# A four-layer vision tower as one unrolled schedule, with its pieces in two groups half a layer apart

## The diff under test

One list of turns for all layers.

All four layers and what follows are walked as one list of turns, unrolled (no loops). A layer has a period of 18 turns. Pieces 0 and 1 are one group; pieces 2 and 3 run 9 turns behind. The feed-forward is done by a group of two, at turns 14 to 17 of its period, and each group of Gelus is followed by a preload of the other activation table, so twice a layer. `REST` starts for a group when it leaves the tower, and its pieces run 0, 3, 9 and 12 turns behind the first. The layer's vectors have two buffers. The query maps and the value maps of the next layer are made and placed at different turns. The merging of expert weights on GpSimd (`merge`) moves from the start of `REST` to the tower's last 32 turns.

```diff
-LAYER_SKEW = 2          # in build()
-REST_SKEW = 3
-TOWER_TURN_BEHIND = {17: 0, 18: 1, 19: 2, 21: 3, 23: 4, 24: 5}
+PERIOD, FORWARD_AT = 18, 14
+LAG, GROUP_LAG = (0, 2, 9, 11), (0, 0, 9, 9)
+CENTRE_TURN, VECTORS_TURN, QUERY_MAPS_TURN, VALUE_MAPS_TURN = 9, 10, 12, 21
+REST_LAG = ((0, 0, 0), (1, 2, 3), (9, 9, 9), (10, 11, 12))
...
+def attending(t, p):
+    i, n = divmod(t - LAG[p], PERIOD)
+    return (i, n) if 0 <= i < LAYERS and n < FORWARD_AT - 2 else None
+
+def forwarding(t, p):
+    i, n = divmod(t - GROUP_LAG[p], PERIOD)
+    return (i, n - FORWARD_AT) if 0 <= i < LAYERS and n >= FORWARD_AT else None
+
+def resting(t, p, steps):
+    for n in range(steps):
+        lag = REST_LAG[p][0 if n < 4 else 1 if n < 12 else 2]
+        if PERIOD * LAYERS + n + lag == t:
+            yield n
...
+def program(rest_steps):
+    turns = PERIOD * LAYERS + rest_steps + max(REST_LAG[-1])
+    ticks = GROUPS + len(CHAIN)
+    for tick in range(ticks):
+        yield "tick", tick
+        if tick >= GROUPS:
+            yield "turn", tick - GROUPS
+    for turn in range(ticks - GROUPS, turns):
+        yield "turn", turn
...
-        lvec = sb("lvec", [128, 7 + 128 + 64 + 3])
+        lvec = sb("lvec", [128, 2, 7 + 128 + 64 + 3])
...
# ScalarE
-            def layer_end(i):
-                act.wait_ge(fvec_ready, i + 1)
-                for p in range(PIECES):
+            def forward(i, n, p):
+                if n == 0:
+                    act.wait_ge(vec_ready, i + 1)
                     for half in range(HALVES):
                         act.wait_ge(hid_psum, TILES * i + 2 * p + half + 1)
                         nc.scalar.activation(PH[:, 2 * p + half, :], bank(p, half)[:, 0:N], ACT.Gelu,
-                                             bias=vec["b1"]).then_inc(hid_ready, 1)
-                nc.scalar.preload_act_table_set("natural_log_exp_and_others")
-                norm_all(3 + 2 * i, 2 * i + 3)
+                                             bias=vec(i, "b1")).then_inc(hid_ready, 1)
+                    if p % 2:
+                        nc.scalar.preload_act_table_set("natural_log_exp_and_others")
+                elif n == 2:
+                    act_square_tokens(act, p, 2 * i + 3)
+                elif n == 3:
+                    act_rstd(act, p, 3 + 2 * i, N)
...
# GpSimd
+            first_merge = PERIOD * LAYERS - FFN_LAYERS * EXPERTS
+            for kind, t in program(len(REST)):
+                if kind == "tick":
+                    embed_tick(t)
+                    continue
...
+                for p in range(PIECES):
+                    if attending(t, p):
+                        attend(*attending(t, p), p)
+                    if forwarding(t, p):
+                        forward(*forwarding(t, p), p)
+                    for step in resting(t, p, len(REST)):
+                        rest(step, p)
+                if layer_at(t, VECTORS_TURN) is not None:
+                    take_vectors(layer_at(t, VECTORS_TURN))
+                if first_merge <= t < first_merge + FFN_LAYERS * EXPERTS:
+                    merge(t - first_merge)
```

More of the change, by code:

```diff
@@ L97, in chain, with layer_at @@
                 yield p, step
[L100 to L121, removed]
+def attending(t, p):
[9 more added lines that the diff above has]
+            yield n
+def layer_at(t, turn):
+    i, n = divmod(t - turn, PERIOD)
+    return i + 1 if n == 0 and 0 <= i < LAYERS - 1 else None
+def program(rest_steps):
[7 more added lines that the diff above has]
+        yield "turn", turn
 def build(nc, d, out):
@@ L706, in pool_rot_pass, with vec @@
                 pool_rot_probs(pool, p, a, n - R_S1)
-        vec = {name: lvec[:, n:n + 1] for n, name in enumerate(["ga", "ba", "bo", "gf", "bf", "b2", "b1"])}
-        lw2, lw1 = lvec[:, 7:71], lvec[:, 71:199]
+        VECTORS = {name: n for n, name in enumerate(["ga", "ba", "gf", "bf", "b1", "bo", "b2"])}
+        def vec(i, name):
+            n = VECTORS[name]
+            return lvec[:, i % 2, n:n + 1]
+        lw2, lw1 = (lambda i: lvec[:, i % 2, 7:71]), (lambda i: lvec[:, i % 2, 71:199])
         egain, eshift, fgain, fshift = (evec[:, n:n + 1] for n in range(4))
@@ L769, in _ @@
             for dst, name in ((winw[:, 0:WIN_HEADS + 3, :], "win_w"), (winv, "win_v"), (rotw, "rot_w"), (roto, "rot_o"), (rotv, "rot_v"), (ffw, "ff_w"),
-                              (rw, "ff_r"), (topw, "top_w")):
+                              (rw, "ff_r"), (topw, "top_w"), (b2d, "top_b2")):
                 sp.dma_start(dst, d[name]).then_inc(w_late, 16)
-            with sp.Fori(1, LAYERS) as i:
-                sp.wait_ge(layer_used, 2 * i)
-                sp.dma_start(LW[:, :], d["layers"][bass.ds(i, 1)].rearrange("a p n -> (a p) n")).then_inc(w_layer, 16)
+            for i in range(1, LAYERS):
+                sp.wait_ge(ab_psum, 2 * i)
+                sp.wait_ge(vec_ready, i)
+                sp.dma_start(LW[:, :], d["layers"][i]).then_inc(w_layer, 16)
             for p in range(PIECES):
@@ L807, in embed_squares, with query_maps @@
                 last.then_inc(sq_psum, 1)
-            def layer_maps(i, first, second):
+            def query_maps(i, first, second):
                 pe.wait_ge(w_layer, 16 * i + 16)
-                pe.wait_ge(wa_step, W_EMBED + 2 * i + 2)
-                nc.tensor.matmul(first[:, 256:258], cen, LW[:, L_VEC + 2:L_VEC + 6:3], start=True, stop=True)
+                nc.tensor.matmul(first[:, 256:258], cen, LW[:, L_VEC + 5:L_VEC + 7], start=True, stop=True)
                 for h in range(HEADS):
@@ L816, in layer_maps, with value_maps @@
                     hp = h // 2
[L817 to L820, removed]
+                    at = 64 * hp
+                    last = nc.tensor.matmul((second if h % 2 else first)[:, at:at + 64],
+                                            LW[r, L_Q + 128 * hp:L_Q + 128 * hp + 128],
+                                            LW[r, L_K + 64 * hp:L_K + 64 * hp + 64], start=True, stop=True)
+                last.then_inc(ab_psum, 1)
+            def value_maps(i, first, second):
+                pe.wait_ge(wa_step, W_EMBED + 2 * i + 2)
+                for h in range(HEADS):
+                    r = rows(h % 2)
+                    hp = h // 2
+                    at = 128 + 64 * hp
+                    last = nc.tensor.matmul((second if h % 2 else first)[:, at:at + 64],
                                             LW[r, L_V + 128 * hp:L_V + 128 * hp + 128],
@@ L823, in layer_maps @@
                 last.then_inc(ab_psum, 1)
[L825 to L860, removed]
+            def attend(i, n, p):
+                if n in (0, 1):
+                    if n == 0:
+                        pe.wait_ge(h_ready[p], 2 * i + 1)
+                        pe.wait_ge(ab_ready, 8 * i + (4 if i else 8))
+                    for h in (2 * n, 2 * n + 1):
+                        pe_query(pe, p, i, h, AB[:, 0, h, :])
+                elif n == 2:
+                    pe.wait_ge(q_ready[p], 4 * i + 4)
+                    pe_values(pe, p, None)
+                elif n < 3 + PASS:
+                    if n == 3 + S0:
+                        pe.wait_ge(keys_ready[p], i + 1)
+                    if n == 3 + S1:
+                        pe.wait_ge(v_ready[p], i + 1)
+                    if n == 3 + PR:
+                        pe.wait_ge(ab_ready, 8 * i + 8)
+                    pe_pass(pe, p, i, n - 3, lambda h: AB[:, 1, h, :])
+                elif n == 4 + PASS:
+                    pe_variance(pe, p, 2 + 2 * i, N)
@@ L861, in layer_end @@
+            def forward(i, n, p):
+                if n == 0:
                     pe.wait_ge(h_ready[p], 2 * i + 2)
-                    if p == 0 and not last_layer:
-                        pe.wait_ge(ab_ready, 8 * i + 16)
+                    pe.wait_ge(vec_ready, i + 1)
                     for half in range(HALVES):
-                        nc.tensor.matmul(bank(p, half)[:, 0:N], lw1[rows(half), :], zv(p)[rows(half)], start=True,
+                        if half == 0 and p in (0, 2) and i < LAYERS - 1:
+                            pe.wait_ge(ab_ready, 8 * i + (12 if p == 0 else 16))
+                        nc.tensor.matmul(bank(p, half)[:, 0:N], lw1(i)[rows(half), :], zv(p)[rows(half)], start=True,
@@ L866, in layer_end @@
                                          stop=True).then_inc(hid_psum, 1)
-                for p in range(PIECES):
+                elif n == 1:
                     pe.wait_ge(hid_ready, TILES * i + 2 * p + 2)
                     for half in range(HALVES):
-                        last = nc.tensor.matmul(bank(p, 0)[rows(half), 0:N], lw2, PH[:, 2 * p + half, :], start=True,
+                        last = nc.tensor.matmul(bank(p, 0)[rows(half), 0:N], lw2(i), PH[:, 2 * p + half, :], start=True,
@@ L914, in embed_tick @@
                         pe_variance(pe, p, 1, N)
[L916 to L928, removed]
             def turned(p, w, w_swapped):
@@ L954, in turn_mask, with rest @@
```

(214 more changed lines are left out.)

98 lines of the change are left out of this document (36 added, 62 removed).

## The computation

```python
for i in range(DEPTH):                       # DEPTH 4, HEADS 4, DH 64, MLP 128
    h = _ln(x, attn_ln_g[i], attn_ln_b[i])
    q, k, v = jnp.split(h @ Wqkv[i], 3, axis=-1)
    ...
    a = jax.nn.softmax(jnp.einsum('bhqd,bhkd->bhqk', q, k) * scale, axis=-1)
    o = jnp.einsum('bhqk,bhkd->bhqd', a, v)
    ...
    x = x + o @ Wo[i] + bo[i]
    h = _ln(x, ff_ln_g[i], ff_ln_b[i])
    x = x + jax.nn.gelu(h @ W1[i] + b1[i], approximate=False) @ W2[i] + b2[i]
return _ln(x, ln_f_g, ln_f_b)
```

## Baseline

| what | value |
|---|---|
| median of 3 runs | 664.27 us (663.09 to 666.58) |
| the profiled execution, its own time | 664.58 us |
| span of its records | 662.5 us |
| busy: PE, weight loads, DVE, ACT, POOL | 585.1, 419.9, 334.3, 395.8, 185.3 us |
| mean granted TensorE clock | 0.936 |

### Profiler output for the unedited kernel

One profiled execution on the slowest core, in us unless ns is written; L12 is line 12 of the kernel. 1 busy time (PEld: TensorE's weight loads), 2 busy tenths in 40 slices (PEclk: granted clock), 3 DMA queues, 4 the chain that ended last, 5 costly groups with the idle time before them and its releaser, 6 DMA issues.

```text
span 662.5 us, 21240 instructions
## 1 busy us (share of the span) xinstructions
PE 585.1 (88%) x9214; PEld 419.9 (63%) x9214; DVE 334.3 (50%) x726; ACT 395.8 (60%) x900; POOL 185.3 (28%) x244
## 2 busy tenths in 40 slices
PE   6999979979988987986699999996988999899996
PEld 5666547737745764763487777665766767665553
DVE  4677544326425524633457745668655487554200
ACT  2789666586567568658837847742543534443664
POOL 9002232112212212224622100247643365420000
PEclk9999999899989989999959999987887988878899
DMA  8999261001000000000000001000000000000000
GB/s 327 422 424 421 78 258 33 2 0 32 3 0 30 0 0 1 3 1 1 1 2 4 2 3 35 2 2 3 3 3 2 3 3 4 3 2 1 1 18 18
DMA packets 7191, 35.67 MB, mean 54 GB/s; under 512 B 3138, under 2 KB 3522, under 8 KB 4802
## 3 DMA queue, kind: packets, MB, share of 16 engines
q1 hardware_dynamic: 7106, 34.42, 13.2%
HBM read 33.86 MB, written 0.56 MB: 52 GB/s over the span
## 4 chain that ended last, share of the span: by engine, by line
PE 63%; ACT 15%; DVE 11%; issue 4%; DMA 3%; POOL 2%; SPq 1%; ACTq 0%; DVEq 0%; POOLq 0%
PE banks L466 8%; PE banks L452 5%; PE banks L546 5%; PE banks L795 4%; PE banks L378 4%; PE banks L345 3%; PE banks L598 3%; DMA arena<-in_img 3%; PE banks L308 3%; PE banks L1084 3%; PE banks L432 2%; PE banks L1002 2%; PE banks L573 2%; PE banks L1071 2%; PE banks L562 2%
## 5 line engine op out<-in xcount | busy, mean ns | idle before, releaser
L426 POOL TENSOR_TENSOR ES<-ES,stats 98x272 f32<-98x272 f32 x48 | 33.2, 692 | 137.2 <-DVE stats L422 137.1
L1171 ACT ACTIVATE arena<-arena 128x3072 f32<-128x3072 f32 x16 | 44.2, 2765 | 19.7 <-DMA arena<-in_img 19.5
L460 ACT COPY arena<-banks 128x272 f32<-128x272 f32 x96 | 32.9, 388 | 36.6 <-PE banks L452 36.2
L1667 POOL TENSOR_TENSOR arena<-arena,NR 128x544 f32<-128x544 f32 x32 | 40.2, 1258 | 51.8 <-DVE NR L1446 51.7
L452 PEld LDWEIGHTS banks<-PH,VT 32*64 32x64 f32 x1536 | 41.7, 135 | 14.6 <-issue 12.2
L546 PE MATMUL banks<-Z,arena 64*128 64x272 f32 x256 | 47.6, 486 | 2.3 <-DVE NR L1446 1.8
L452 PE MATMUL banks<-PH,VT 32*64 32x68 f32 x1536 | 48.5, 228 | 0.9 <-ACT arena L460 0.9
L795 PE MATMUL banks<-arena,VT 128*64 128x256 f32 x384 | 46.6, 393 | 2.0 <-DMA arena<-in_img 1.9
L308 PE MATMUL banks<-SQ,consts 128*128 128x272 f32 (+1 forms) x112 | 37.5, 438 | 11.8 <-ACT SQ L317 8.5
L339 POOL TENSOR_SCALAR Z<-NR,lvec 128x272 f32<-128x272 f32 x32 | 21.2, 666 | 93.9 <-DVE NR L333 74.0
L345 PE MATMUL banks<-Z,AB 128*128 128x272 f32 x128 | 37.0, 410 | 5.6 <-POOL Z L339 4.5
(11 more groups left out here) (208 smaller groups left out, 1283.2 us busy)
## 6 DMA issues: line engine op xcount, KB each, us to landing
arena<-in_img SPq DMA_DIRECT2D x16, 1536.0 KB, 15.3
arena<-in_ff_r SPq DMA_DIRECT2D x1, 2064.0 KB, 11.1
LW<-in_layers SPq DMA_DIRECT2D x4, 483.5 KB, 3.5
arena<-in_rot_w SPq DMA_DIRECT2D x1, 1216.0 KB, 6.3
PH<-in_w_patch SPq DMA_DIRECT2D x1, 768.0 KB, 3.9
arena<-in_win_w SPq DMA_DIRECT2D x1, 704.0 KB, 4.0
out<-arena SPq DMA_DIRECT2D x8, 68.0 KB
arena<-in_top_w SPq DMA_DIRECT2D x1, 512.0 KB, 3.4
```

The lines of the kernel that those rows point to most:

```text
L426: nc.gpsimd.tensor_tensor(probs(p, half), probs(p, half), per_row(rc, p, half), ALU.mult).then_inc(probs_ready[p], 1)
L460: nc.scalar.copy(QO[:, p, j:IMG:4, :, :].rearrange("p s h t -> p s (h t)"), bank(p, j % 2)[:, 0:N].rearrange("p (s c) -> p s c", s=SETS)). ...
L1171: nc.scalar.activation(sqi[tick % SQ_RING], img[tick % RING], ACT.Square).then_inc(img_sq, 1)
L1667: nc.gpsimd.tensor_tensor(q, q, NR[:, p].rearrange("p k (i t) -> p k i t", t=T), ALU.add).then_inc(r_done[p], 1)
```

## On the chip

The edit cost 7.9% of the run time.

The changed kernel takes 715.1 us (median of 4 runs, 711.0 to 720.5) against 664.5 us before (663.1 to 666.6): a ratio of 1.0785, with a 95% interval of 1.073 to 1.0839. It is slower by about 50 us. The profile after is that of an execution of 718.8 us, the second longest of the four.

The account below looks back on a forecast made before the run. The prediction took the tower as bound by TensorE, but not tightly, with idle time where all four pieces end a layer together. It summed 664.3 - 16 + 8 = 656 us, range 640 to 669.

Parts of the forecast that it names:

- The change removes no matmul: TensorE over the whole kernel: the change fills idle time with the other two pieces' attention and takes away no matmul.
- A stall of about 3 us at each pair's Gelus: Twice a tower layer, the other pair's exponentials queue behind ScalarE's table loads and Gelus, about 4.2 us; estimated stall 3 us.
- Idle time of a layer from 8.3 to 6 us, -8 us over the tower: TensorE's idle time where pieces end a layer shrinks from 8.3 to 6 us; over four layers -8 us.
- -8 us at the tower's end: First pair already in the window stage while the second finishes the tower, cutting into 10.7 us idle: -8 us.
- +5 us for the first nine turns: Only two pieces fill the first nine turns, estimated at half a microsecond a turn: +5 us.
- +3 us for three thinner turns at the end: Last piece ends twelve turns behind the first instead of nine: three turns at 3 us, a third lost, +3 us.
- The rival named, eight Gelu stalls of the full 4.2 us, 669 us: Tower Gelus: 34 us of stalls replace about 33, start and end costs stay, window gain halves: 669 us; slower given 0.22.

## Looking back

### Why the prediction was wrong

The forecast was 656 us (640 to 669), faster; it became 715.1 us. **The cause is TensorE's granted clock.** The same 9214 matmul records cost 639.3 instead of 585.1 us of busy time, which is the whole difference of the spans (54.2 of 54.5 us), while TensorE's idle time stayed at 77 us. The mean clock fell from 0.936 to 0.853, so that TensorE ran at 1.2 instead of 2.4 GHz for about 211 instead of 85 us. It is the lags that do most of this: with the old distances of the pieces put back (and with them the turn of the value maps and layer 0's threading into the patch embedding) and the unrolling, the table loads and the merging kept, the kernel took 677.4 us, so that 37.7 of the 50.6 us lost were gone. And it is the clock through which they do it in the tower: with 72 matmuls added where TensorE waits, 37.4 us of work, the kernel got faster. Its four runs took 689.9 to 707.6 us, all below the 711.0 us of the changed kernel's fastest. In its trace the tower takes 222.5 instead of 243.3 us at a clock of 0.98 instead of 0.83, because the work other than the added takes 182.2 instead of 215.6 us. (Those two traces are 29 us apart, more than the medians, 702.8 and 715.1 us.)

The Trainium skill (TensorE: Matmul & The Clock Gate, HAM oscillation) prices time at the low clock as that time multiplied by (1 - 1.2/2.4). For the 126 us added here that estimate is 63 us; the trace shows 54.2 us, so it agrees roughly, and the measurement decides.

- **"The change removes no matmul", so the busy time was taken as fixed.** This is the step that failed. The prediction summed idle time only and carried TensorE's busy time over unchanged. A layer did keep its 691 or 692 records, but their busy time rose from 47.7 to 54.0 us and the layer from 54.7 to 61.0 us. The clock stood in the profile (0.97 over the layers, 0.87 in the rotary stage), and no term of the sum and no rival used it.
- **A stall of about 3 us at each pair's Gelus, from 4.2 us in which ScalarE is held.** The mechanism was right at one pair of the layer looked at: Gelu table load, four Gelus and the load back took 4.2 us (180.03 to 184.26 us), the other pair's exponential stood behind them, and TensorE waited 2.09 us for its probabilities. At the other pair's Gelus that wait was 0.30 us at most, and a wait of 1.87 us for the norm's scaling on GpSimd came just ahead of them; waits for that scaling add up to 9.8 us in the tower and have no term. But above all the stall was priced as a wait alone. From within the 2.09 us on the clock stood at 1.2 GHz for 13.6 us, in which TensorE was busy 12.7 us; at the full clock that work would take about half, an estimate of 6 us lost for one wait of 2.
- **Idle time of a layer from 8.3 to 6 us, -8 us over the tower** (four times 2.3 would be 9). It didn't come: 6.9 us idle in a layer against 7.0 before. One long passage where all four pieces end the layer became two shorter ones with nearly the same sum, now among the other pair's small attention matmuls.
- **-8 us at the tower's end.** Here too the gain was counted in waits. Part of it came: the waits of the window values for their queries fell from 6.3 us in four to 2.5 us in two, the longest still 1.98 us. But that stage's clock fell from 0.94 to 0.83, and with the tower's end overlapped, everything up to the rotary stage still took 24 us more.
- **+5 us for the first nine turns, +3 us for three thinner turns at the end.** No run separates these two terms. The price of the distances lay elsewhere, in the busy time. With the pieces evenly three turns apart from the later stages' twelfth step on (3, 6, 9 and 12 behind instead of 0, 3, 9 and 12, so that the last still ends twelve turns behind), the kernel took 699.9 us, 15.2 less; the rotary stage took 204.4 instead of 226.8 us and its busy time 184.3 instead of 204.2. The tower's lags alone put back gave 696.4 us, 18.7 less.
- **The rival named, eight Gelu stalls of the full 4.2 us, 669 us.** It named the right side for a reason that did not hold: the sum of the waits did not grow, and the longest wait for the turned probabilities anywhere in the tower was 2.1 us.

Two things stay open. The first is what in TensorE's work makes the clock fall: in the kernel before, it fell behind 5.7 us without any idle time as well, so that waits aren't the whole of it, and the added matmuls both filled waits and put full-size work among small. The second is that with the old distances the kernel is still 13 us slower than before (ratio 1.0199, 1.0121 to 1.0277). That too is busy time at a lower clock (598.5 us at 0.916), part of it in the rotary stage, whose pieces stand at their old distances again (204.3 against 196.8 us). Which of the remaining parts (two groups of Gelus, merging beside the tower, other order of the stages' start) moves the clock there was not tried, nor were added matmuls in the rotary stage.

### What to carry to other kernels

Where TensorE sets the time, its busy time isn't a constant of the program: read the granted clock by stage, and ask of a new order what it leaves TensorE to do around each wait. Spreading one long wait into several shorter ones among small matmuls can leave the idle time as it was and cost the clock. To tell a loss of clock from a loss by waiting, compare busy time at equal counts, and add matmuls where the engine waits: if the kernel gets faster and its granted clock rises, it was the clock.

### What the runs showed of the hardware that had not been expected

- A few short waits cost more than their own length: behind a stretch in which TensorE was busy 3.3 of 6.3 us, the clock stayed at 1.2 GHz for 13.6 us, in which TensorE was busy 12.7 us with small attention matmuls, norms and queries; it was back at 2.4 GHz in the course of the eight 128x128x272 projection records (3.13 us instead of 2.00).
- The longest single wait around that fall was 2.09 us, the clock fell 1.2 us into it, and the engine did work between the waits. In the kernel before, the clock fell behind 5.7 us without any wait, the last 3 us of them mainly matmuls with weights of 32x64 and 64x64.
- Matmuls that nothing needs were worth more than they cost: with 14 added, a layer took 55.7 us at a clock of 0.97 with 2.2 us idle, against 61.0 us without them and 54.7 us for the same layer in the kernel before.
